# Next image's transpose of x moved behind its last scores, finer waits ahead of the first weighing, and another order of the ScalarE's drains

### What does this kernel compute?

```python
q, k, v = Wq @ xf + bq, Wk @ xf + bk, Wv @ xf + bv        # q, k with 16 channels
attn = softmax(q.T @ k / 4)
x = gamma * (v @ attn.T) + x
t = tokens(x)
h = ln(t) @ qkv_w + qkv_b                                  # 8 heads
attn = (q_h @ lunchbox) * scale ; res = attn summed over lunchbox's columns, times v_h
t = t + res @ proj_w + proj_b
probs = softmax(ln(t) @ router_w.T) ; two best experts, gates
t = t + sum over the two of gate * (silu(ln(t) @ w1.T) * (ln(t) @ w3.T)) @ w2.T
```

### What was edited?

- TensorE turns the next image's x (`project_xt(i+1)`) no longer in the middle stage but at the end of `image(i)`, behind the last `scores_by_key`. `order_a` follows: this use of both banks now comes behind the scores' and, in `bank_a0`, behind `turn_out(i, 0)`.
- In the middle stage `turn_ln1(i, 0)` follows `project_qk(i+1)` directly, and `project_v` is split: its first half (`bank_a0`) stands ahead of `rank(i-1)`, its second behind `turn_ln1(i, 1)`.
- The first weighing of an image waits for each exponential ahead of the product that uses it, in place of both banks' last ahead of all eight.
- ScalarE does `stack_sums(i+1)` ahead of `gate_exps(i-1)`, and `keep_xt(i+1)` behind the last `exps(i+1)`.
- VectorE's `attended(i, n)` waits at n = 0 and n = 4 for the half of `xt` that it reads; SyncE's `load_x` (from the third image on) and the load of `w2_s[2]` wait for `project_xt` in place of `project_v`.

```diff
@@ order_a
-                return [("qk", i, 0), ("xt", i, 0), ("v", i, 0)] + [("scores", i, n) for n in range(TILES)] + [("rows", i, 0)]
+                return [("qk", i, 0), ("v", i, 0)] + [("scores", i, n) for n in range(TILES)] + [("rows", i, 0)]
...
-                    order += [("turned", i, 0)] * (h == 0)
+                    order += [("turned", i, 0)] * (h == 0) + [("xt", i + 1, 0)]
@@ SyncE
-                bank = (Cb if i == 1 else A)[1]
-                sp.wait_ge(bank.filled, bank.full(i - 1, "v"))
+                if i == 1:
+                    sp.wait_ge(Cb[1].filled, Cb[1].full(0, "v"))
+                else:
+                    sp.wait_ge(A[1].filled, A[1].full(i - 1, "xt"))
@@ TensorE weigh_values
-                if n == 0:
-                    for s in S:
-                        pe.wait_ge(s.drained, s.after(i, "scores", TILES // 2 - 1))
...
                 for m in range(TILES):
+                    if n == (2 if i == 0 else 0):
+                        pe.wait_ge(S[m % 2].drained, S[m % 2].after(i, "scores", m // 2))
@@ TensorE image
                 if not last:
                     project_qk(i + 1)
-                    project_xt(i + 1)
                 turn_ln1(i, 0)
+                if not last:
+                    project_v(i + 1, 0)
                 if not first:
                     rank(i - 1)
                 turn_ln1(i, 1)
                 if not last:
-                    project_v(i + 1)
+                    project_v(i + 1, 1)
...
+                if not last:
+                    project_xt(i + 1)
@@ ScalarE image
-                    gate_exps(i - 1)
                 if not last:
                     stack_sums(i + 1)
-                    keep_xt(i + 1)
+                if not first:
+                    gate_exps(i - 1)
...
                     for m in range(TILES):
                         exps(i + 1, m)
+                    keep_xt(i + 1)
@@ VectorE attended
+                if n % 4 == 0:
+                    dve.wait_ge(A[n // 4].drained, A[n // 4].after(i, "xt"))
```

More of the change, by code:

```diff
@@ L334, in _ @@
             last = IMAGES - 1
-            sp.wait_ge(A[1].filled, A[1].full(last, "v"))
+            sp.wait_ge(A[1].filled, A[1].full(last, "xt"))
             sp.dma_start(w2_s[2], w2T[:, 2]).then_inc(loaded["w2"], 16)
@@ L406, in project_xt, with project_v @@
                     last.then_inc(A[h].filled, 1)
-            def project_v(i):
-                for h in range(2):
-                    pe.wait_ge(A[h].drained, A[h].before(i, "v"))
-                    for j in range(4):
-                        n = 4 * h + j
-                        last = mm(bank_a[h][:, j * C:(j + 1) * C], xc[:, n * P:(n + 1) * P], wvT_s[:])
-                    last.then_inc(A[h].filled, 1)
+            def project_v(i, h):
+                pe.wait_ge(A[h].drained, A[h].before(i, "v"))
+                for j in range(4):
+                    n = 4 * h + j
+                    last = mm(bank_a[h][:, j * C:(j + 1) * C], xc[:, n * P:(n + 1) * P], wvT_s[:])
+                last.then_inc(A[h].filled, 1)
             def scores_by_query(i, n):
```

### Where does the old version spend its time?

The page is one execution under the profiler, slowest core; times in us unless marked ns, Lnnn a source line. Parts: engine busy times, 40 slices in busy tenths (PEclk is TensorE's granted clock), DMA queues, the critical chain, the costliest instruction groups (busy, mean ns, idle before and its releaser), DMA issues.

```text
span 511.9 us, 9140 instructions
## 1 busy us (share of the span) xinstructions
PE 438.1 (86%) x2833; PEld 376.1 (73%) x2833; DVE 318.0 (62%) x872; ACT 194.2 (38%) x374; POOL 155.8 (30%) x161
## 2 busy tenths in 40 slices
PE   5889999998999988999968879788488899999925
PEld 2568777896677966678957769688388799999913
DVE  6845777457965568686686677873233445555526
ACT  4060624515327234136127335333233344444413
POOL 1021000010314320223326823355345544444410
PEclk9689889999799999799979899998888999999965
DMA  7090100001000002000003101122222222222149
GB/s 210 0 302 2 42 1 1 1 2 41 17 16 23 23 11 74 21 21 23 12 12 110 40 16 38 44 59 73 80 54 63 64 53 65 64 64 64 43 156 353
DMA packets 23621, 30.20 MB, mean 59 GB/s; under 512 B 5074, under 2 KB 16978, under 8 KB 23448
## 3 DMA queue, kind: packets, MB, share of 16 engines
q1 hardware_dynamic: 19256, 20.63, 13.2%
q0 software_dynamic: 4320, 8.99, 5.2%
HBM read 17.44 MB, written 12.16 MB: 58 GB/s over the span
## 4 chain that ended last, share of the span: by engine, by line
PE 60%; DVE 19%; issue 8%; ACT 5%; DMA 3%; SPq 2%; another core or an unknown queue 2%; POOL 0%; DVEq 0%; POOLq 0%; ACTq 0%
PE bank_c L390 24%; PE bank_s L390 21%; PE bank_a L390 6%; PE bank_c L703 3%; DVE values_sb L1030 2%; DVE probs_sb L1402 1%; DVE qk_hi_sb L1358 1%; DVE row_max_sb L965 1%; PE bank_a L570 1%; DMA probs_sb<-y_dram 1%; DVE lnT_lo_sb L1196 1%; ACT probs_sb L799 1%; PE bank_c L463 1%; DVE row_max_sb L1305 1%
## 5 line engine op out<-in xcount | busy, mean ns | idle before, releaser
L1469 POOL DMA_INDIRECT y_dram<-probs_sb x71 | 68.1, 960 | 95.3 <-ACT probs_sb L903 92.8
L1427 POOL DMA_INDIRECT xs_dram<-ln_rows_sb,slots_sb x64 | 66.8, 1043 | 96.0 <-ACT values_sb L842 54.0
L390 PE MATMUL bank_c<-v_ext_sb,probs_sb 128*128 128x129 f32 x512 | 62.3, 278 | 4.7 <-issue 3.5
L390 PEld LDWEIGHTS bank_c<-v_ext_sb,probs_sb 128*128 128x128 f32 x512 | 60.3, 193 | 7.2 <-issue 5.4
L842 ACT ACTIVATE values_sb<-bank_s,g_head_sb 128x1024 fp32r<-128x1024 f32 x32 | 35.4, 1114 | 77.9 <-PE bank_s L390 65.1
L390 PE MATMUL bank_c<-values_sb,wp_hi_sb 128*128 128x256 f32 x256 | 54.8, 293 | 0.0
L390 PE MATMUL bank_s<-probs_sb,lnT_hi_sb 128*128 x142 | 53.0, 373 | 2.0 <-DVE lnT_lo_sb L1196 1.2
L1419 POOL TENSOR_TENSOR rstd_sb<-var_eps_sb,minus_half_sb 128x4 f32<-128x4 f32 x16 | 16.5, 1030 | 111.8 <-DVE var_eps_sb L996 111.8
L390 PEld LDWEIGHTS bank_c<-values_sb,wp_hi_sb 128*128 128x128 f32 x256 | 43.3, 194 | 5.7 <-issue 4.8
L390 PE MATMUL bank_s<-w_rest_sb,lnT_hi_sb 128*128 x142 | 46.7, 329 | 0.0
L390 PE MATMUL bank_s<-probs_sb,lnT_lo_sb 128*128 x142 | 46.7, 329 | 0.0
(11 more groups left out here) (195 smaller groups left out, 897.1 us busy)
## 6 DMA issues: line engine op xcount, KB each, us to landing
probs_sb<-xs_dram SPq DMA_DIRECT2D x71, 66.0 KB
probs_sb<-y_dram SPq DMA_DIRECT2D x16, 256.0 KB, 6.3
w_rest_sb<-in_w_dram SPq DMA_DIRECT2D x1, 2728.0 KB, 13.9
xc_sb<-in_x_dram SPq DMA_DIRECT2D x4, 512.0 KB, 3.3
y_dram<-probs_sb POOLq DMA_INDIRECT x71
xs_dram<-ln_rows_sb,slots_sb POOLq DMA_INDIRECT x64
xs_dram<-pads_sb SPq DMA_DIRECT2D x1, 528.0 KB, 7.2
xs_dram<-pads_sb SPq DMA_DIRECT2D x8, 66.0 KB
```

The source lines that it names most:

```text
L390: return nc.tensor.matmul(bank, lhsT, rhs, start=start, stop=stop)
L1427: G.indirect_dma_start(xs_dram, bass.IndirectOffsetOnAxis(ap=slots[:, i, k:k + 1], axis=0), ln2x(i)[:, k // TILES, k % TILES, :], None).th ...
L1469: G.indirect_dma_start(y_dram, bass.IndirectOffsetOnAxis(ap=x_rows[k][:, C:C + 1].bitcast(I32), axis=0), y_rows[k], None).then_inc(scatter ...
```

### What were the times without the change?

| | |
|---|---|
| runs | 515.53, 515.05, 510.92 us, median 515.05 |
| the profiled execution | 513.75 us, its span 511.9 us, so 1.85 us lie around the span |
| TensorE busy | 438.1 us of the span (86%) |
| VectorE, ScalarE, GpSimd busy | 318.0, 194.2, 155.8 us |
| mean granted TensorE clock | 0.915 of full speed |
| one image, from one `project_qk` to the next image's weighing | 48.93, 51.35, 55.57 us for images 0, 1, 2 |

### What did the forecast say?

The prediction took TensorE, with holes, as the path; gains of 1.06 + 0.39 + 1.85 + 0.39 + 3.13 = 6.82 us gave 506.9 from the profiled execution and 508.2 from the median, forecast 507.6, range 502.5 to 512.5.

### Faster or slower?

New time over old: 0.9854, so faster.

| | before | after |
|---|---|---|
| median of four runs | 512.99 us (510.36 to 515.53) | 504.25 us (502.92 to 507.93) |
| ratio | | 0.9854, 95% interval 0.981 to 0.9898 |
| the profiled execution | 513.75 us, span 511.9 | 503.66 us, span 501.9 |
| mean granted clock | 0.915 | 0.925 |

The changed kernel is 8.7 us faster by the medians, and 10.0 us shorter by the two profiled spans.

The account below looks back on a forecast made before the run.

Parts of the forecast that it names:

- The sum: Middle stages of images 0, 1, 2 gain 1.06, 1.85, 3.13 and two boundaries 0.39 each: 6.82 us.
- The chain from the end of L1002 to `head_sums`: Middle stage: handover to TensorE, second half's turning, cast, low part, then the wait to `head_sums`: 3.67 us.
- The boundary: Between images, twice: 0.39 us gained, not 1.16, because x's turning of 0.93 moves into the hole.
- The next one late: Middle stage: once the hole is gone, everything behind waits for VectorE's L1002, ending at 120.14 in image 1.
- the low clock behind the hole: Image 2's middle stage: 1.2 GHz from 189.3 to 192.7; assumed gone, gain 3.13 us, otherwise 1.85.
- The price of nothing: First weighing: a wait per product costs nothing; if each weight load were paid openly, the step loses 1.15 us.
- The forecast's own row: Image 0's first weighing before: 8 passes with waits took 1.07 us, against 1.09 without.
- The clock rival: Heads: image 1 goes the way of image 2 and loses 4.2 us, giving 511.8; chance 0.2.
- a sign of being wrong: Image 1: a low clock between the heads' third and eighth would show the forecast wrong.
- the mirror: Rival: image 2 goes the way of image 1 and gives 4.2 us back, 503.4; chance 0.12.
- both at once cancel out: Image 1 losing 4.2 us while image 2 gives 4.2 back; no chance of its own.
- fewer holes should mean less low clock: Against the slower case (517.6, chance 0.03): the change removes TensorE idle time, and image 2's low stretches followed idle time.

Follow-up runs that it names:

- the experiment in which images 1 and 2 change places: Kernel before with only VectorE's set_slots and set_gates moved behind the fourth row maximum; 507.83 us, ratio 0.9836.
- the version behind the fourth maximum: Changed kernel with VectorE's set_slots and set_gates moved from behind the first row maxima to behind the fourth; 498.81 us, ratio 0.9707.
- the version behind the seventh maximum: Changed kernel with VectorE's set_slots and set_gates moved behind the seventh row maximum; 510.27 us, ratio 0.9936.
- the filled wait: Changed kernel with eight extra, unread products on TensorE where it waits 2.55 us for VectorE in images 1 and 2; 504.18 us, ratio 0.9764.

### Why was the forecast right, and where it was off?

**The sum held.** The three middle stages and two boundaries were to give 6.82, and gave 0.98 + 1.77 + 3.04 + 0.51 + 0.51 = 6.81 us. Single terms were off by little, in both directions. The chain from the end of L1002 to `head_sums` was put at 3.67 and measured 3.77 (117.60 to 121.37), so each middle stage gained some 0.1 less. The boundary was put at 0.39 and gained 0.51: turning x took 0.88 where I had 0.93, and the eight products 1.79 where I had 1.86 (97.37 - 95.58).

**The next one late** was VectorE's L1002, as forecast: TensorE waits 0.59 us for it, and ScalarE's four sums and exponentials ended before its second cast was asked for. In image 2 the low clock behind the hole did go, and the gain was 3.04 against 1.77; the experiment in which images 1 and 2 change places shows that the difference of 1.27 is the clock's alone.

**The price of nothing** for eight waits is confirmed: 16 passes with waits take 1.79 us, and took 1.86 without. The forecast's own row was weaker than it said, since its 8 passes hold two waits, one for each exponential, where the change has one ahead of every product. The rule of the Trainium skill ("TensorE: Matmul & The Clock Gate", section "Architectural detail: the array is 16× 32×32, not 1× 128×128") is that the queue can pull weight loads ahead of running matmuls; the 1.79 us agree with its doing so across waits that are already met, and no run here shows a weighing whose waits are met late product by product. `bank_a1` had 0.48 us to spare, against 0.36. Between images 2 and 3 nothing stayed: TensorE waits 0.52 us for VectorE at 240.23, 8.43 behind the last scores, before 8.42.

**The clock rival came true, and its price was paid back.** "The clock moves with the work" had image 1 go the way of image 2 for 4.2 us. It did, in both profiles of the changed kernel: the wait of 2.55, the low clock behind it, and heads 3.10 longer. It stood between the third and the eighth of image 1's heads, which the forecast had named as a sign of being wrong. Its price of 4.2 was too high: it is the whole difference of 55.57 and 51.35, and 1.27 of that lies in the middle stages (11.44 against 10.17) and was already in the sum as image 2's gain, so 2.95 was left for the heads, close to the 3.10. But the mirror came with it (image 2 gained 1.56, image 0 1.62), so the heads were even at 0.08. I had written that both at once cancel out and gave that case no weight of its own; it is what happened. Nothing in the forecast said that the heads would come out even, so this part of its being right is luck.

**The 3.3 us below the forecast** lie where no step spoke of. By the two profiled executions, 513.75 less 6.82 is 506.93 and 503.66 was measured: of these 3.27 us the experts' part gave 3.73 and the heads 0.08, and the start took 0.60 back. By the medians, 1.4 us are the base, since before measured 512.99 with a fourth run where the forecast started from 514.4, the middle of 513.75 and 515.05. With the same code the experts' part took from 206.2 to 210.1 us in the ten profiles of the experiments that I read in full (206.5 in the kernel before with VectorE's block moved, 210.1 in the changed kernel's second profile against 208.15 in its first), so before's 211.88 is long, for all these kernels. The later load of `w2_s[2]` isn't it: the three of the ten that load it as before took 206.5 to 208.7. The granted clock of the part was 0.91 in before and 0.92 in the changed kernel. I read it as spread between executions; what sets it wasn't tried and stays open.

### What carries over to other kernels?

Sum a change over the stages, cut at the same instructions in both traces; here the sum of the middle stages and boundaries was right to 0.1 us, while medians of the same kernel differed by 2.6 and one kernel's runs by 14. An engine that has been given its holes back runs into the next engine's late work: look at once for what VectorE or ScalarE does in a block that nobody waits for, and move it to where that engine idles. Moving such a block also moves everything that waits for it, here scatters on another engine, and it has to be followed that far: by the medians it gained 8 us behind the fourth row maximum, and behind the seventh it gained nothing (3 us more, with intervals that overlap). And where the named releaser of a wait is unknown, look up what the instruction waits for in the code, and when that was done.

### What did the hardware show that was not expected?

**The clock often fell behind TensorE's own long waits.** In the heads and scores by key of images 1 and 2 the fourteen profiles show 13 waits of TensorE of 2.07 to 5.38 us. Behind 11 of them the granted clock was at the 1.2 GHz level within about 1 us, for 3.4 or 6.8 us, once from within the wait; two (2.50 and 2.07 us long) were followed by full clock, both with a low stretch earlier in the same heads. But ten low stretches began in the same stages with no wait of over 0.6 us in the 8 us before, and the longest are among these: 10.2 us from 194.1 in image 2 of the changed kernel, and as much or more in five other profiles. So the waits are not the only cause, and that they are one is argued from how often it happened; the filled wait, for the reason given there, doesn't prove it. The forecast had argued that fewer holes should mean less low clock; it held for the middle stage, while in the heads the wait was new and the low clock with it.

**Other engines stood behind back-to-back scatters.** One scatter of 128 rows every 1.26 us, six or more in a row, went with stalls of 3.1 to 6.1 us on ScalarE and VectorE (6.97 with ScalarE's own idle time in it) whose releaser the profile gives as `remote`. In all of them the awaited semaphore is one that TensorE raises, and the product for it had ended some 2 to 6 us before, by TensorE's modelled ends; elsewhere in the same profile this takes 0.04 us (a product ends at 149.49 and its exponential starts at 149.53, block behind the seventh maximum). The changed kernel has such a stall as well, in image 3: six scatters in a row from 283.00, and ScalarE idle for 4.37 us until 291.46, of which TensorE's product, ended at 289.76, explains all but 1.7; before has the same from 293.44. TensorE worked on through it.

```profile
291.46 0.27 ACT L860 CAST lnT_hi_sb<-bank_a 128x128 fp32r<-128x128 f32 x1 [4.37 <-remote]
...
289.49 0.27 PE L569 MATMUL bank_a<-cst_s_sb,probs_sb 128*128 128x128 f32 x1
```

Not every series does it: seven in a row from 265.94 in the changed kernel's image 3, and six from 140.32 in image 1 of the version behind the fourth maximum, went without. In the first stall of the version behind the seventh maximum (152.52 to 155.87) a packet of instructions began to land between 153.5 and 154.0, and in some of the others one landed too, in more of them (208.7 to 212.05 is one) none. The Trainium skill ("DMA: Bandwidth & Descriptors", section "Queues, rings and completion order") says that a transfer engine takes turns between its queues packet by packet, and that one queue row is kept for the runtime's own work, refills among it. Whether a load waits behind scatters in that way no run here shows, and most of the stalls had no load in them.
